# A routed decoder layer on one core: the final norm's shift moved from VectorE to ScalarE, groups placed two slots later, second table spread

## The chip, the cores and the metric

One core of a Trainium2 chip. The metric is the device time of one execution in microseconds (us), the median over runs; lower is better. Engines are named as in the profile: PE is TensorE (PEld its weight loads), DVE VectorE, ACT ScalarE, POOL GpSimd, SP SyncE, which only issues DMAs here.

## The reference

A post-norm decoder layer over 32 sequences of 256 tokens of width 256, in fp32: self-attention with 8 heads, cross-attention with 4 heads over 120 context rows, then a mixture of 8 experts with the two best per token. After each of the three the input is added and a layer norm without weights follows.

```python
x = _layernorm(x + self_attention(x))
x = _layernorm(x + cross_attention(x, ctx))
probs = softmax(x_flat @ router_w.T)
weights, indices = top_k(probs, 2)
hidden = relu(einsum('nc,ecf->nef', x_flat, w1))
out_all = einsum('nef,efc->nec', hidden, w2)
out = sum(take(out_all, indices) * weights[:, :, None], axis=1)
x = _layernorm(x + out)
```

## The kernel before

**Two stages.** In the first, 16 pairs of sequences run through both attentions and the router as a software pipeline. Each token's row is sent by an indirect DMA of GpSimd to the list of each of its two experts in DRAM (`expert_rows`). In the second, 71 slots of 256 rows each run through one expert. The lists of the first 14 pairs fill slots 0 to 17 (first table), all the rest slots 18 to 70 (second table). A table tells for each slot the row to load and the expert.

**One slot.** SP loads its rows (L600) as soon as the slot six before is done with its buffer. Then come three steps, each of which TensorE begins and ScalarE and VectorE end. rT: TensorE transposes the rows (L960), ScalarE rounds them (L1119) and the expert's w1 (L1125), VectorE writes the low parts of both (L1555, L1562), since each product is made of three products of rounded parts. up: 12 matmuls (L652), Relu on ScalarE (L1130), low part on VectorE (L1567). down: 12 matmuls (L652), then VectorE converts the row numbers to integers (L1574, into `bdest`) and adds the weighted result to half the input row (L1576, twice). GpSimd sends the two halves to `expert_results` by these row numbers (`b_send`, L1676).

**Groups.** The last norm runs over 16 groups of two sequences, `c_...` functions. SP loads the two results of each token (L627, one DMA for each sequence; the first is summed by VectorE, the second by GpSimd). VectorE sums half (L1598), GpSimd the other half (L1687). VectorE takes statistics (L1604 twice, L1610) and variance plus epsilon (L1612); GpSimd raises it to the power -1/2, here called the root (L1692). VectorE forms the shift, -mean x root (L1617), and ScalarE norms four tiles with it (L1149) and stores them (L1155).

**What sets the order.** The order of every engine in the first stage and up to slot 17 is written out by hand in lists (`DVE_TAIL` and others). From slot 18 on `b_passes` makes it: at step n an engine does rT of slot n, up of n - 1, down of n - 2 (GpSimd: the send of n - 2), and then the group work whose place is at most n. `PLACE[p]` is the place of group p: VectorE's sum stands at PLACE - 1, the two statistics at PLACE and PLACE + 1, mean and variance at PLACE + 2, the shift at PLACE + 3.5; GpSimd's sum at PLACE, its root at PLACE + 3; ScalarE's norms at PLACE + 4.2 and + 5.2, the store at + 6.2. Work whose place lies behind the last step is done in order after it. SP issues group p's loads at its step PLACE + 2 (or 71), where step n stands ahead of the row load of slot n, and first waits for the sends of all slots that group p needs (26 for the first group). Every engine works strictly in its order, so a wait holds up all that follows.

**The second table.** `late_tables` makes it on VectorE in three parts, 29 small operations of which each waits for the one before. The first part also gives the places for eight pad writes, which SP issues (L594) ahead of the table's own transfer (L605). Then come the row loads of slots 11 and on; this order of SP stands in `SP_TAIL`.

```python
PLACE = [max(EARLY + E + 3 + 3 * p, done_before(p) + 3) for p in range(C_GROUPS)]   # EARLY 18, E 8

("load", 10, None), ("padrows", 0, None), ("padrows", 1, None), ("tabload", 1, None), ("load", 11, None)
```

Of the kernel before, what the change touches and what calls it, by code (L numbers as in the profile page):

```python
# [25 lines left out]
I32 = mybir.dt.int32  # L26
# [6 lines left out]
P = 128  # L33
# [7 lines left out]
T = S // P  # L41
# [183 lines left out]
def build(nc, x, ctx_in, mask, w_qkv, b_qkv, w_proj, b_proj, w_q, w_kv, w_o, router_w, w1, w2, consts, out):  # L225
# [9 lines left out]
    with ExitStack() as stack:  # L235
# [125 lines left out]
        bdest = sb("bdest", [P, RING, T], I32)  # L361
# [15 lines left out]
        crstd = sb("crstd", [P, CQ, CB * T])  # L377
        cshift = sb("cshift", [P, CQ, CB * T])
# [50 lines left out]
        filled_ready = sem("filled_ready")  # L429
        tab_pad_ready = sem("tab_pad_ready")  # L430
# [95 lines left out]
        PLACE = [max(EARLY + E + 3 + 3 * p, done_before(p) + 3) for p in range(C_GROUPS)]  # L526
# [4 lines left out]
        def _(sp):  # L531
# [77 lines left out]
            def early_rows(n):  # L609
                if n == 0:  # L610
                    sp.wait_ge(ln1_var, PAIRS * NB)
                    sp.wait_ge(rows_sent, 16 * TT * TOPK * EARLY_PAIRS)
                    load_table(0)
                if n >= RING:
                    sp.wait_ge(bempty[4 + n % 2], (n - RING) // 2 + 2)
                load_rows(n, n % RING)
# [14 lines left out]
            for n in range(EARLY, USED + 1):  # L631
                while issued < C_GROUPS and (PLACE[issued] + 2 <= n or n == USED):
                    for k in range(SENDS):
                        sp.wait_ge(by_sent[k], 16 * T * len(range(k, done_before(issued), SENDS)))
                    for j in range(CB):
                        load_sums(issued, j)
                    issued += 1
                if n < USED:
                    sp.wait_ge(bempty[4 + n % 2], (n - RING) // 2 + 2)
                    load_rows(n, n % RING)  # L640
# [358 lines left out]
        def _(act):  # L999
# [127 lines left out]

            def b_up(g, s):
                act.wait_ge(bfull[2 + s % 2], HALF * g + s // 2 + 1)
                nc.scalar.activation(bhT[:, s % 2, 0, :], psum[2 + s % 3][:, :], ACT.Relu).then_inc(bhT_head, 1)  # L1130

# [12 lines left out]
            def c_norm(p, half):  # L1144
                q = p % CQ
                if half == 0:
                    act.wait_ge(cshift_ready, p + 1)
                for i in range(half * T, (half + 1) * T):
                    last = nc.scalar.activation(csum[:, q, i, :], csum[:, q, i, :], ACT.Identity,  # L1149
                                                bias=cshift[:, q, i:i + 1], scale=crstd[:, q, i:i + 1])  # L1150
                last.then_inc(cout_ready, 1)

            def c_store(p):
                act.wait_ge(cout_ready, 2 * p + 2)
                act.dma_start(out_groups[p], csum[:, p % CQ, :, :].rearrange("p (b t) c -> p b (t c)", b=CB))\  # L1155
                   .then_inc(cout_stored[p % CQ], 16)

            work = []
            for p in range(C_GROUPS):
                work += [(PLACE[p] + 4.2, lambda p=p: c_norm(p, 0)), (PLACE[p] + 5.2, lambda p=p: c_norm(p, 1)),  # L1160
                         (PLACE[p] + 6.2, lambda p=p: c_store(p))]
# [3 lines left out]
        def _(dve):  # L1165
# [404 lines left out]
            def b_down(g, s):  # L1570
# [3 lines left out]
                nc.vector.tensor_copy(bdest[:, s, :], bx[:, s, :, D + 1])  # L1574
# [31 lines left out]
            def c_mean(p):  # L1606
                q = p % CQ
                for i in range(CB * T):
                    dve.wait_ge(cstats_ready, p * (CB * T) + i + 1)
                    nc.vector.bn_aggr(cmv[:, q, i, :], cstats[:, q, i, :]).then_inc(cmv_ready, 1)  # L1610
                dve.wait_ge(cmv_ready, (p + 1) * (CB * T))
                nc.vector.tensor_scalar(cve[:, q, :], cmv[:, q, :, 1], 4.0 * EPS, None, ALU.add).then_inc(cve_ready, 1)  # L1612

            def c_shift(p):
                q = p % CQ
                dve.wait_ge(crstd_ready, p + 1)
                nc.vector.scalar_tensor_tensor(cshift[:, q, :], cmv[:, q, :, 0], -1.0, crstd[:, q, :], ALU.mult,  # L1617
                                               ALU.mult).then_inc(cshift_ready, 1)

            work = []  # L1620
            for p in range(C_GROUPS):
                work += [(PLACE[p] - 1, lambda p=p: c_sum(p)), (PLACE[p], lambda p=p: c_stats(p, 0)), (PLACE[p] + 1, lambda p=p: c_stats(p, 1)),
                         (PLACE[p] + 2, lambda p=p: c_mean(p)), (PLACE[p] + 3.5, lambda p=p: c_shift(p))]
# [3 lines left out]
        def _(pool):  # L1627
# [43 lines left out]
            def b_send(g, s):  # L1671
                pool.reg_mov(due, HALF * g + s // 2 + 2)
                pool.wait_ge(setup_done, 1)
                pool.wait_ge(bempty[4 + s % 2], due)
                for t in range(T):
                    pool.indirect_dma_start(results, bass.IndirectOffsetOnAxis(ap=bdest[:, s, t:t + 1], axis=0),  # L1676
# [12 lines left out]

            def c_root(p):  # L1690
# [4 lines left out]
            for p in range(C_GROUPS):  # L1695
                work += [(PLACE[p], lambda p=p: c_sum(p, 1)),
                         (PLACE[p] + 3, lambda p=p: c_root(p))]
# [47 lines left out]
```

## Time and profile before

| | us |
|---|---|
| median of 3 runs | 1229.24 (1228.33 to 1231.12) |
| profiled execution, its own time | 1229.41 |
| its span, first to last instruction | 1227.6 |
| busy: PE, DVE, ACT, POOL | 1050.0, 923.0, 829.9, 420.1 |
| first slot's rows loaded from | 879.1 |
| first group's loads issued | 1019.1 |

A line of a timeline gives the start, the length, the engine, the line of the kernel, the operation, the tiles (out<-in), the sizes, and the count of operations merged into it; in brackets follows the time that the engine stood idle before it and what ended that. Operations of one engine overlap at their ends, so what one costs in a row of them is the distance from its start to the next start. The buffers of several phases share memory and keep the name of the first: `sb_qk_area` holds the slot's rows and w1, `sb_w` also w1 itself and a slot's results, `sb_self_rows` the loaded rows, `sb_pads` the groups' sums, and `sb_a_rows`, `sb_x`, `sb_x2T`, `sb_qxT`, `sb_w` the groups' loaded results.

### The profile page before, as it was taken

The page shows a single profiled execution, that of the slowest core. Times are in us where ns is not written, and L with a number is a line of the kernel's source. Part 1 is how long each engine was busy: PE and PEld are TensorE (multiplying, and loading weights), DVE is VectorE, ACT ScalarE, POOL GpSimd, SP SyncE. Part 2 cuts the span into 40 slices and gives each one's busy share as a digit, 9 for nine tenths or more (in the row PEclk, how much of TensorE's full clock was granted, in tenths as well). Part 3 has the DMA queues.
Part 4 walks back from the last instruction along what each step waited for, and adds up shares of the span by engine and source line. Part 5 has one row for each costly group of instructions (what it writes and reads, how often), then busy time and mean ns, then how long its engine had stood idle before and what let it go on. Part 6 is the DMA issues. An engine that isn't in the chain of part 4 may idle for free.

```text
span 1227.6 us, 33347 instructions
## 1 busy us (share of the span) xinstructions
PE 1050.0 (86%) x10984; PEld 861.9 (70%) x10984; DVE 923.0 (75%) x2634; ACT 829.9 (68%) x2542; POOL 420.1 (34%) x418
## 2 busy tenths in 40 slices
PE   3357999999999999999999999996886998888881
PEld 2235676777767777677677776775675998888881
DVE  3536587787787877868678687787679887999993
ACT  1545778878888788887888878876453554555552
POOL 0001022331422304314133141341345555667674
PEclk9568999999999999999999999999898999999996
DMA  4041010110101101011011010110425556777764
GB/s 108 1 155 28 2 29 28 42 58 11 53 30 40 52 10 53 34 36 53 9 53 43 28 53 17 44 42 12 147 70 159 169 158 201 246 244 257 240 224 171
DMA packets 60101, 104.63 MB, mean 85 GB/s; under 512 B 14393, under 2 KB 23353, under 8 KB 60025
## 3 DMA queue, kind: packets, MB, share of 16 engines
q1 hardware_dynamic: 39560, 59.37, 15.8%
q0 software_dynamic: 12960, 35.54, 7.9%
q10 hardware_dynamic: 7504, 8.76, 2.2%
q8 instruction: 41, 0.67, 0.2%
q14 instruction: 36, 0.29, 0.1%
HBM read 55.50 MB, written 48.14 MB: 84 GB/s over the span
## 4 chain that ended last, share of the span: by engine, by line
PE 54%; DVE 22%; issue 8%; ACT 6%; DMA 4%; POOL 3%; DVEq 1%; SPq 1%; ACTq 0%; POOLq 0%
PE bank L652 30%; PE bank L712 4%; ACT bank L1044 3%; DVE sb_nmax L1264 3%; PE bank L861 3%; PE bank L775 3%; PE bank L742 2%; PE bank L891 2%; DVE sb_w L1576 2%; DVE sb_qk_area L1562 2%; POOL expert_results L1676 2%; PE bank L737 1%; DVE sb_cshift L1617 1%; PE bank L906 1%; PE bank L881 1%
## 5 line engine op out<-in xcount | busy, mean ns | idle before, releaser
L652 PE MATMUL bank<-sb_split_area 128*128 128x256 f32 (+1 forms) x1728 | 300.8, 327 | 16.1 <-DVE sb_split_area L1231 13.0
L652 PEld LDWEIGHTS bank<-sb_split_area 128*128 128x128 f32 x1728 | 252.8, 193 | 53.9 <-issue 20.5
L1044 ACT ACTIVATE bank<-bank,sb_nmax 128x256 f32<-128x256 f32 x512 | 231.5, 461 | 67.3 <-DVE sb_nmax L1264 67.3
L1668 POOL DMA_INDIRECT expert_rows<-sb_x,sb_place x128 | 126.3, 986 | 261.8 <-DVE sb_place L1461 225.6
L1676 POOL DMA_INDIRECT expert_results<-sb_w,sb_bdest x142 | 144.4, 1017 | 98.8 <-DVE sb_w L1576 73.2
L1264 DVE TENSOR_REDUCE sb_nmax<-bank 128x2 f32<-128x512 f32 x256 | 158.9, 684 | 8.8 <-PE bank L712 8.0
L1650 POOL TENSOR_TENSOR sb_rstd<-sb_var_eps,sb_minus_half 128x2 f32<-128x2 f32 x64 | 48.0, 752 | 336.5 <-DVE sb_var_eps L1319 336.5
L652 PE MATMUL bank<-sb_qk_area 128*128 128x256 f32 x852 | 126.2, 300 | 38.0 <-DVE sb_qk_area L1562 38.0
L1062 ACT ACTIVATE sb_w<-bank 128x512 f32<-128x512 f32 x256 | 133.1, 623 | 31.7 <-PE bank L742 31.7
L652 PEld LDWEIGHTS bank<-sb_qk_area 128*128 128x128 f32 x852 | 111.9, 200 | 44.3 <-DVE sb_qk_area L1562 44.2
L652 PE MATMUL bank<-sb_split_area,sb_bhT 128*128 x852 | 119.0, 291 | 2.4 <-DVE sb_bhT L1567 2.2
L652 PEld LDWEIGHTS bank<-sb_split_area,sb_bhT 128*128 128x128 f32 x852 | 112.4, 199 | 3.6 <-issue 3.5
L1044 ACT ACTIVATION_READ_ACCUMULATOR bank<-bank,sb_nmax 128x1 f32 x512 | 112.9, 220 | 0.0
L1099 ACT ACTIVATE bank<-bank,sb_nmaxx 128x120 f32<-128x120 f32 x256 | 86.4, 344 | 17.4 <-DVE sb_nmaxx L1359 17.4
L712 PE MATMUL bank<-sb_qk_area 32*128 32x256 f32 x1536 | 64.7, 300 | 25.0 <-ACT bank L1044 14.2
L1119 ACT CAST sb_qk_area<-bank 128x512 fp32r<-128x512 f32 x71 | 41.4, 583 | 62.2 <-PE bank L960 62.2
L712 PEld LDWEIGHTS bank<-sb_qk_area 32*128 32x128 f32 x1536 | 52.4, 190 | 42.8 <-issue 42.8
L1247 DVE SCALAR_TENSOR_TENSOR sb_qk_area<-bank,sb_bqk,sb_qk_area 128x512 fp32r<-128x512 f32 x64 | 45.5, 747 | 45.1 <-ACT sb_qk_area L1019 44.3
L1125 ACT CAST sb_qk_area<-sb_w 128x512 fp32r x71 | 44.1, 621 | 47.5 <-DVE sb_bhT L1567 37.0
L764 PE MATMUL bank<-sb_w,sb_self_rows 128*32 128x256 f32 x1024 | 70.2, 393 | 0.0
L742 PE MATMUL bank<-sb_qk_area 32*128 32x256 f32 x1536 | 67.9, 286 | 0.0
L1073 ACT CAST sb_split_area<-bank 128x512 fp32r<-128x512 f32 x64 | 37.3, 582 | 42.5 <-PE bank L906 23.7
(192 smaller groups left out, 2056.9 us busy)
## 6 DMA issues: line engine op xcount, KB each, us to landing
sb_self_rows<-expert_rows SPq DMA_DIRECT2D x71, 258.0 KB, 3.2
sb_self_rows<-in_x SPq DMA_DIRECT2D x16, 512.0 KB, 3.9
out<-sb_pads ACTq DMA_DIRECT2D x16, 512.0 KB, 3.1
sb_a_rows<-expert_results SPq DMA_DIRECT2D x12, 512.0 KB, 5.6
sb_w<-in_L_ffn_w SPq DMA_DIRECT2D x2, 2048.0 KB, 12.4
sb_x<-expert_results SPq DMA_DIRECT2D x8, 512.0 KB, 6.5
sb_ctx_tm<-in_ctx SPq DMA_DIRECT2D x16, 240.0 KB, 4.1
expert_results<-sb_w,sb_bdest POOLq DMA_INDIRECT x142, 3.8
```

Source lines behind the costliest of these rows:

```text
L652: mm = pe.matmul(dst, lhs(a, c), rhs(b, c), start=(c == 0 and a == b), stop=(c == C - 1 and a == 1))
L712: mm = pe.matmul(bank(("s", arg, r))[:, t * S:(t + 1) * S], qkT[rows, x, g, b * S + t * P:b * S + (t + 1) * P], qkT[rows, y, C + g, b * S: ...
L742: mm = pe.matmul(bank(("z", arg, r))[:, k * S:(k + 1) * S], qkT[rows, x, C + g, b * S + k * P:b * S + (k + 1) * P], qkT[rows, y, g, b * S: ...
L764: mm = pe.matmul(bank(use)[HD * r:HD * (r + 1), g * S:(g + 1) * S], v_sb[:, b * T + k, h * HD:(h + 1) * HD], pT[:, (b * G + g) % 2, r, k * ...
L1044: last = nc.scalar.activation(ps[:, t * S:(t + 1) * S], ps[:, t * S:(t + 1) * S], ACT.Exp, bias=nmax[:, b, t, h:h + 1], accum_out=esum[:, ...
L1062: nc.scalar.activation(pT[:, (b * G + g) % 2, r, :], bank(use)[:, :], ACT.Exp).then_inc(*freed(use))
L1099: last = nc.scalar.activation(ps[:, n * M:(n + 1) * M], ps[:, n * M:(n + 1) * M], ACT.Exp, bias=nmaxx[:, b, i, g, t:t + 1], accum_out=esum ...
L1247: nc.vector.scalar_tensor_tensor(qkT[:, 1, j, :], bank(("qk", j))[:, :], bqk[:, j:j + 1], qkT[:, 0, j, :], ALU.add, ALU.subtract).then_inc ...
L1264: nc.vector.tensor_reduce(nmax[:, b, :, R * g + r], bank(use)[:, :].rearrange("p (t s) -> p t s", t=T), AX.X, ALU.max, negate=True).then_i ...
L1650: nc.gpsimd.tensor_tensor(rstd[:, k, b * T:(b + 1) * T], var_eps[:, k, b * T:(b + 1) * T], minus_half[:, :], ALU.pow).then_inc(ready, 1)
L1668: pool.indirect_dma_start(lists, bass.IndirectOffsetOnAxis(ap=place[:, i, k:k + 1], axis=0), x2[:, k, i, :], None).then_inc(rows_sent, 16)
L1676: pool.indirect_dma_start(results, bass.IndirectOffsetOnAxis(ap=bdest[:, s, t:t + 1], axis=0), by[:, s % SENDS, t, :], None).then_inc(by_s ...
```

## The change

The conversion of the row numbers goes from VectorE's down step to ScalarE, behind the Relu of the up step (`b_dest`), with a wait for the send of the slot six before; SP waits for it ahead of a row load and GpSimd ahead of a send. VectorE's shift goes away: VectorE writes the negated mean (`cneg`), and ScalarE multiplies it by the root in four operations of one column each, ahead of the first half of the norms. All places are two slots later. The three parts of the second table stand apart in VectorE's order. GpSimd's group work passes through `behind`, which moves places 71 and 72 to 72. The last group's second half is normed by VectorE.

```diff
-    ("up", 6, None), ("rank", 0, 15), ("table2", 0, None), ("table2", 1, None), ("table2", 2, None),
-    ("down", 5, None), ("rT", 8, None), ("up", 7, None), ("down", 6, None), ("rT", 9, None), ("up", 8, None),
-    ("down", 7, None), ("rT", 10, None), ("up", 9, None), ("down", 8, None), ("rT", 11, None), ("up", 10, None),
+    ("up", 6, None), ("rank", 0, 15), ("down", 5, None), ("rT", 8, None), ("table2", 0, None),
+    ("up", 7, None), ("down", 6, None), ("rT", 9, None), ("table2", 1, None), ("up", 8, None), ("down", 7, None),
+    ("table2", 2, None), ("rT", 10, None), ("up", 9, None), ("down", 8, None), ("rT", 11, None), ("up", 10, None),
...
-        bdest = sb("bdest", [P, RING, T], I32)
+        bdest = sb("bdest", [P, SENDS, T], I32)
...
-        PLACE = [max(EARLY + E + 3 + 3 * p, done_before(p) + 3) for p in range(C_GROUPS)]
+        PLACE = [max(EARLY + E + 5 + 3 * p, done_before(p) + 3) for p in range(C_GROUPS)]
...
                     sp.wait_ge(bempty[4 + n % 2], (n - RING) // 2 + 2)
+                    sp.wait_ge(bdest_ready, n - RING + 1)
...
+            def b_dest(g, s):
+                n = g * RING + s
+                if n >= SENDS:
+                    act.wait_ge(by_sent[n % SENDS], (n // SENDS) * (16 * T))
+                nc.scalar.copy(bdest[:, n % SENDS, :], bx[:, s, :, D + 1]).then_inc(bdest_ready, 1)
+
             def b_up(g, s):
                 act.wait_ge(bfull[2 + s % 2], HALF * g + s // 2 + 1)
                 nc.scalar.activation(bhT[:, s % 2, 0, :], psum[2 + s % 3][:, :], ACT.Relu).then_inc(bhT_head, 1)
+                b_dest(g, s)
...
                 if half == 0:
-                    act.wait_ge(cshift_ready, p + 1)
+                    act.wait_ge(crstd_ready, p + 1)
+                    act.wait_ge(cneg_ready, p + 1)
+                    for i in range(CB * T):
+                        nc.scalar.activation(cshift[:, q, i:i + 1], cneg[:, q, i:i + 1], ACT.Identity,
+                                             scale=crstd[:, q, i:i + 1]).then_inc(cshift_ready, 1)
+                    act.wait_ge(cshift_ready, CB * T * (p + 1))
...
             for p in range(C_GROUPS):
-                work += [(PLACE[p] + 4.2, lambda p=p: c_norm(p, 0)), (PLACE[p] + 5.2, lambda p=p: c_norm(p, 1)),
-                         (PLACE[p] + 6.2, lambda p=p: c_store(p))]
+                work += [(PLACE[p] + 4.2, lambda p=p: c_norm(p, 0))]
+                if p + 1 < C_GROUPS:
+                    work += [(PLACE[p] + 5.2, lambda p=p: c_norm(p, 1))]
+                work += [(PLACE[p] + 6.2, lambda p=p: c_store(p))]
...
-                nc.vector.tensor_copy(bdest[:, s, :], bx[:, s, :, D + 1])
...
                 dve.wait_ge(cmv_ready, (p + 1) * (CB * T))
+                nc.vector.tensor_scalar(cneg[:, q, :], cmv[:, q, :, 0], -1.0, None, ALU.mult).then_inc(cneg_ready, 1)
                 nc.vector.tensor_scalar(cve[:, q, :], cmv[:, q, :, 1], 4.0 * EPS, None, ALU.add).then_inc(cve_ready, 1)
 
-            def c_shift(p):
-                q = p % CQ
+            def c_norm_last():
+
+                p, q = C_GROUPS - 1, (C_GROUPS - 1) % CQ
                 dve.wait_ge(crstd_ready, p + 1)
-                nc.vector.scalar_tensor_tensor(cshift[:, q, :], cmv[:, q, :, 0], -1.0, crstd[:, q, :], ALU.mult,
-                                               ALU.mult).then_inc(cshift_ready, 1)
+                for i in range(T, 2 * T):
+                    last = nc.vector.tensor_scalar(csum[:, q, i, :], csum[:, q, i, :], cmv[:, q, i, 0:1], crstd[:, q, i:i + 1],
+                                                   ALU.subtract, ALU.mult)
+                last.then_inc(last_half, 1)
...
-                         (PLACE[p] + 2, lambda p=p: c_mean(p)), (PLACE[p] + 3.5, lambda p=p: c_shift(p))]
+                         (PLACE[p] + 2, lambda p=p: c_mean(p))]
+            work += [(PLACE[-1] + 3, c_norm_last)]
...
                 pool.wait_ge(bempty[4 + s % 2], due)
+                pool.wait_ge(bdest_ready, g * RING + s + 1)
...
+            def behind(place):
+
+                return place if place < USED or place > USED + 1 else USED + 1
+
...
-                work += [(PLACE[p], lambda p=p: c_sum(p, 1)),
-                         (PLACE[p] + 3, lambda p=p: c_root(p))]
+                work += [(behind(PLACE[p]), lambda p=p: c_sum(p, 1)),
+                         (behind(PLACE[p] + 3), lambda p=p: c_root(p))]
```

## Rows read from the trace of the kernel before

**Rows 1.** TensorE's timeline ahead of the groups: start, us, line, operation, count
```profile
1010.42 1.67 PE L652 MATMUL bank<-sb_qk_area 128*128 128x256 f32 x12
...
1013.71 1.68 PE L652 MATMUL bank<-sb_qk_area 128*128 128x256 f32 x12
```

**Rows 2.** Windows, three periods: PE, PEld, DVE, ACT, POOL busy; clock; DMA share
```profile
1093.28:1131.23 37.95, 32.79 (x253) 31.37 (x253) 35.27 (x87) 21.34 (x39) 26.05 (x25) 0.96 0.75 252
```

**Rows 3.** VectorE's timeline in one period; in brackets idle time and its releaser
```profile
1093.28 1.27 DVE L1617 SCALAR_TENSOR_TENSOR sb_cshift<-sb_router_T,sb_crstd 128x4 f32<-128x4 f32 x1 [0.72 <-POOL sb_crstd L1692]
...
1095.23 0.67 DVE L1555 TENSOR_TENSOR sb_qk_area<-bank,sb_qk_area 128x512 fp32r<-128x512 f32 x1
1095.82 0.68 DVE L1562 TENSOR_TENSOR sb_qk_area<-sb_w,sb_qk_area 128x512 fp32r<-128x512 f32 x1
...
1097.02 0.28 DVE L1574 CAST sb_bdest<-sb_self_rows 128x2 int32<-128x2 f32 x1
1097.08 0.87 DVE L1576 SCALAR_TENSOR_TENSOR sb_w<-bank,sb_self_rows 128x256 f32<-128x256 f32 x2
1097.87 0.37 DVE L1610 BATCH_NORM_AGGREGATE sb_router_T<-sb_router_T 128x2 f32<-128x6 f32 x4
...
1098.35 0.69 DVE L1598 TENSOR_TENSOR sb_pads<-sb_x 128x512 f32<-128x512 f32 x1
...
1101.62 0.74 DVE L1604 BATCH_NORM_STATS2 sb_router_T<-sb_pads 128x6 f32<-128x256 f32 x2
```

**Rows 4.** GpSimd's timeline in the same period
```profile
1105.73 1.27 POOL L1687 TENSOR_TENSOR sb_pads<-sb_x2T 128x512 f32<-128x512 f32 x1
```

**Rows 5.** Timeline of all engines in an early pair
```profile
109.80 2.36 POOL L1644 TENSOR_TENSOR sb_self_rows<-sb_self_rows,sb_bproj 128x1024 f32<-128x1024 f32 x1 [4.95 <-DVE sb_var_eps L1319]
110.14 2.05 DVE L1279 TENSOR_TENSOR sb_nb<-sb_nmax,sb_lse 128x16 f32<-128x16 f32 x1 [0.48 <-ACT sb_lse L1055]
```

**Rows 6.** Timelines of VectorE and TensorE at the first group
```profile
1023.25 0.69 DVE L1598 TENSOR_TENSOR sb_pads<-sb_a_rows 128x512 f32<-128x512 f32 x1 [5.46 <-DMA sb_a_rows<-expert_results]
...
1025.20 2.93 PE L652 MATMUL bank<-sb_qk_area 128*128 128x256 f32 x12 [4.65 <-DVE sb_qk_area L1562]
```

**Rows 7.** Timelines of VectorE, TensorE, SP around the second table
```profile
927.08 1.74 DVE L1574 CAST sb_bdest<-sb_self_rows 128x2 int32<-128x2 f32 x1
...
946.65 0.21 DVE L1517 CAST sb_slot_int<-sb_slot_col 128x2 int32<-128x2 f32 x1
...
948.96 2.93 PE L652 MATMUL bank<-sb_qk_area 128*128 128x256 f32 x12 [9.40 <-DVE sb_qk_area L1562]
...
957.28 0.66 PE L960 MATMUL bank<-sb_const,sb_self_rows 128*128 128x128 f32 x4
...
954.40 4.82 SPq L600 DMA_DIRECT2D sb_self_rows<-expert_rows  x4
```

**Rows 8.** A small ScalarE operation by its line: ns, min/median/max
```profile
L1055 ACT ACTIVATE sb_lse<-sb_esum x32: 215/262/306, 42.6 to 839.1; 128x16 f32<-128x16 f32 x32
```

**Rows 9.** ScalarE's timeline at the last group
```profile
1222.21 2.07 ACT L1149 ACTIVATE sb_pads<-sb_pads,sb_cshift,sb_crstd 128x256 f32<-128x256 f32 x4 [1.62 <-DVE sb_cshift L1617]
```

**Rows 10.** SP's timeline; landings of all 32 group loads, of those into sb_qxT
```profile
1103.13 0.56 SPq L627 DMA_DIRECT2D sb_qxT<-expert_results  x1
...
DMA to landing us min/median/max: 3.6/6.5/7.9
...
DMA to landing us min/median/max: 3.6/6.1/6.9
```

**Rows 11.** Timelines of VectorE and GpSimd at the end of the slots
```profile
1199.24 0.37 DVE L1610 BATCH_NORM_AGGREGATE sb_router_T<-sb_router_T 128x2 f32<-128x6 f32 x4
...
1206.54 1.04 POOL L1692 TENSOR_TENSOR sb_crstd<-sb_cve,sb_chalf 128x4 f32<-128x4 f32 x1
```

**Rows 12.** SP's table and row loads by line: ns, first and last start
```profile
L605 SPq DMA_DIRECT2D sb_tab<-sb_slot_int x2: 825/874/923, 876.0 to 948.5; - x2
...
L600 SPq DMA_DIRECT2D sb_self_rows<-expert_rows x71: 337/338/877, 879.1 to 1181.7; - x71
```

More of the change, by code:

```diff
@@ L377, in build @@
         crstd = sb("crstd", [P, CQ, CB * T])
+        cneg = sb("cneg", [P, CQ, CB * T])
         cshift = sb("cshift", [P, CQ, CB * T])
@@ L429, in build @@
         filled_ready = sem("filled_ready")
+        bdest_ready = sem("bdest_ready")
+        last_half = sem("last_half")
+        cneg_ready = sem("cneg_ready")
         tab_pad_ready = sem("tab_pad_ready")
@@ L639, in _ @@
                     sp.wait_ge(bempty[4 + n % 2], (n - RING) // 2 + 2)
+                    sp.wait_ge(bdest_ready, n - RING + 1)
                     load_rows(n, n % RING)
@@ L1153, in c_store @@
             def c_store(p):
-                act.wait_ge(cout_ready, 2 * p + 2)
+                if p + 1 < C_GROUPS:
+                    act.wait_ge(cout_ready, 2 * p + 2)
+                else:
+                    act.wait_ge(cout_ready, 2 * p + 1)
+                    act.wait_ge(last_half, 1)
                 act.dma_start(out_groups[p], csum[:, p % CQ, :, :].rearrange("p (b t) c -> p b (t c)", b=CB))\
@@ L1159, in _ @@
             for p in range(C_GROUPS):
-                work += [(PLACE[p] + 4.2, lambda p=p: c_norm(p, 0)), (PLACE[p] + 5.2, lambda p=p: c_norm(p, 1)),
-                         (PLACE[p] + 6.2, lambda p=p: c_store(p))]
+                work += [(PLACE[p] + 4.2, lambda p=p: c_norm(p, 0))]
+                if p + 1 < C_GROUPS:
+                    work += [(PLACE[p] + 5.2, lambda p=p: c_norm(p, 1))]
+                work += [(PLACE[p] + 6.2, lambda p=p: c_store(p))]
             b_passes([b_rows_T, b_up, None], work)
@@ L1674, in b_send @@
                 pool.wait_ge(bempty[4 + s % 2], due)
+                pool.wait_ge(bdest_ready, g * RING + s + 1)
                 for t in range(T):
-                    pool.indirect_dma_start(results, bass.IndirectOffsetOnAxis(ap=bdest[:, s, t:t + 1], axis=0),
+                    pool.indirect_dma_start(results, bass.IndirectOffsetOnAxis(ap=bdest[:, (g * RING + s) % SENDS, t:t + 1], axis=0),
                                             by[:, s % SENDS, t, :], None).then_inc(by_sent[s % SENDS], 16)
```

## The prediction, made before the changed kernel was run

> **What bounds the kernel now.** I read the busy time by stretches first, then the stretch of the groups engine by engine, then the two places where TensorE stands still for longest. Before the groups start, TensorE sets the pace: the twelve matmuls of one slot's up step start 3.29 us after those of the slot before, each set taking 1.67 us [rows 1]. From there to the end of the slots the pace falls to 12.65 us per three slots (a period), a third of the stretch in [rows 2], in which VectorE is busy 35.27 of 37.95 us and TensorE 32.79. Three slots at 3.29 would be 9.9. So VectorE bounds this stage. Its own order shows why [rows 3]: in every period the shift L1617 costs 0.72 us of waiting for GpSimd's root, then 1.27 us of its own, for 128x4 elements. It cannot proceed because GpSimd's sum L1687 follows directly on the root and is running when the shift is due; the two last equally long, 1.27 us [rows 4]. The same thing shows far from here: a 128x16 subtraction of two SBUF tensors took 2.05 us and ended when GpSimd's addition beside it did [rows 5]. So a VectorE operation with two SBUF inputs that is due while GpSimd adds large tensors stands until GpSimd ends.
>
> Two standstills come on top. VectorE waits 5.46 us for the first group's load, TensorE 4.65 us behind it, and TensorE's next twelve matmuls take 2.93 us [rows 6]. And TensorE waits 9.40 us while VectorE builds the second table [rows 7].
>
> **The change, part by part.** The sum is made against the profiled execution: 1229.41 us, of which 1227.6 are span. It lies 0.2 us above the median of the runs, so the forecast needs no correction. About 0.2% is what a measurement of this kernel can tell from no change.
>
> Row numbers to ScalarE. VectorE gives up its conversion L1574 in each slot. Pipelined it holds up the next operation by 0.06 us (start to start in [rows 3]) while it lasts 0.28; between these I take 0.08 each, 0.25 us per period, as the distance is what counts on a busy engine. ScalarE gains three small operations per period, and four for the shift. The nearest row is a 128x16 ScalarE operation of 0.26 us [rows 8]; the other end is a norm over 256 columns, four of which take 2.07 us, or 0.52 each [rows 9]. I take 0.26, the closer in size: 1.8 us per period beside the 7.1 us (21.34 over three) that ScalarE is busy now [rows 2]. That is 8.9, under VectorE's new sum below, so it costs nothing; if that cover fails, the next slot's rounding of w1 is late, VectorE's L1562 behind it, then TensorE. The new waits: ScalarE waits for the send of the slot six back, with its norms and the next slot's copies queued behind. VectorE waits for the same send today, less than a slot later, and never idles for it: zero. SP's wait ahead of a row load and GpSimd's ahead of a send are for a conversion that ran before the down step for which both wait anyway: zero, but for an instruction each.
>
> The shift. VectorE loses 0.72 + 1.27 = 1.99 us per period and gains the negated mean: 0.1, as five small operations of mean and variance take 0.48. What is left of VectorE's period from [rows 3]: per slot 0.59 (rows' low part), 1.20 (w1's and the hidden layer's) and 0.79 (down), 2.58 in all, times three is 7.74; twice the statistics at 0.68 (from the shift's end, 1094.55, to the next operation shown), 1.36; mean, variance and negation 0.58; the group's sum 0.6. Together 10.3 us. But the time that L1617 lost to GpSimd does not vanish with it. Counted from the statistics at 1101.62, the w1 step of the second slot is due 0.68 + 2.58 + 0.68 + 0.59 = 4.53 us later, and GpSimd's sum runs from 4.11 to 5.38 us after them [rows 3, 4]. L1562 has two SBUF inputs, so I let it stand 0.85 us: **11.1 us per period**. The ends are 0 (it slips in ahead) and 1.27 (a whole sum). The Trainium skill (SBUF — State Buffer, "Who interferes with whom") says that a VectorE instruction with two SBUF inputs contends with a GpSimd one that reads SBUF, and that whichever issues first keeps the port pair to its end; the trace agrees where GpSimd was first (2.05 us in [rows 5]). By that rule the period is 11.1 us with GpSimd first and 10.3 with L1562 first; no run here shows the second order yet.
>
> The next limit is the loading of groups. SP issues a load 4.78 us after VectorE began the sum of the group before (1098.35 to 1103.13 in [rows 3, 10]); 0.1 of that goes with the conversion. A load lands after 3.6 to 7.9 us, median 6.5, and those that VectorE alone waits for are like the 6.1 at the median of one buffer [rows 10]. So 4.68 + 6.5 = 11.2 us per period. The two limits are nearly equal, and now one is late, now the other: I take 11.3.
>
> Two slots later. PLACE becomes 31 + 3p for all sixteen groups. The first sum stands two slots further on, 6.6 us at 3.29, more than the 5.46 that it waits, while its load goes out as soon as the same 26 slots have been sent. The standstill goes. VectorE's stretch, from the end of slot 26's down (1023.25 - 5.46 = 1017.79 [rows 6]) to that of slot 68's (1199.24 [rows 11]), is now 181.5 us. It becomes 2 x 3.29 + 40 x 11.3 / 3 = 157.3: **-24.2 us**.
>
> The second table. Spreading it fills TensorE's 9.40 us with up and down steps. But SP's queue puts the table's transfer ahead of slot 11's row load, and slot 11's transposes, at 957.28, wait for that load already today (issued 954.40) [rows 7]. The last table step ends at 946.86. In the new order three down steps, two hidden-layer steps and two rounds of rows and w1 come ahead of its end: 3 x 0.79 + 2 x 0.6 + 2 x 1.19 = 6.0 us later. Against that, the conversion at 927.08 stands 1.74 us behind GpSimd's copy [rows 7] and is gone from VectorE; of this I take 1.0, as steps of TensorE and ScalarE bound the gate chain between (ends 0 and 1.7). Table ready at 951.9. For the first table the first row load followed 3.1 us after its transfer's start, 876.0 to 879.1 [rows 12], with nothing else queued; now 7.5 pass from the table's end to the load, since pad writes stand in the queue. 951.9 + 3.1 = 955.0, against 954.40: 0.6 later. TensorE then stands for almost 9 us before slot 11 rather than before slot 8, and its slow restart, 2.93 for 1.67 in one set and part of the next, is no longer covered by the wait for slot 11: 1.8 (ends 0 and 2.5). Together **+2.4 us**; ends -1 and +4.
>
> The tail. The function that holds GpSimd's group work behind the last sends acts only on places 71 and 72; with 31 + 3p no place or place + 3 is either, so it does nothing. But with PLACE moved, the root (1.04) and sum (1.27) that stand between the last two slots' sends [rows 11, 4] fall before both, partly into idle time: between 0 and -2.4, I take **-1.5**. The last group's split norm saves two of four operations, about 1.0 of 2.07 [rows 9], and the four shift operations ahead of it cost 4 x 0.26, as much again: 0.
>
> Sum: -24.2 + 2.4 - 1.5 = -23.3; 1229.4 - 23.3 = **1206.1 us**.
>
> **The rivals.** First, the blocking falls the other way: L1562 starts before GpSimd's sum, and what comes second waits. The 0.4 us between the two starts (4.1 against 4.5) speak against it; for it, that GpSimd gets one wait more ahead of each send. VectorE's period is then 10.3, the load's 4.68 + 6.1 = 10.8: 40/3 x 0.5 less, 1199.4 us. Chance 0.17.
>
> Second, the loads get slower as the same bytes pass in less time (the DMA share is 0.75 already [rows 2]). Half-way from the median of 6.5 to the longest of 7.9, the period is 4.68 + 7.2 = 11.9: 8 us more, 1214.1. For it: bursts of load, store and sends coincide; against it: the rows in question already stem from such bursts. Chance 0.18.
>
> Third, slower than before: ScalarE becomes the bound. Its seven new operations stand in order between a slot's Relu and the next slot's copies, the shift's four before a wait for themselves. The gain of 23.3 is used up at a period of 11.3 + 23.3 x 3 / 40 = 13.05; ScalarE reaches that when each takes (13.05 - 7.1) / 7 = 0.85 us, more than the 0.52 of a norm. At 0.95 the period is 13.75 and the time 1239. Chance 0.08, spread over sizes: 0.04 slower than before, 0.02 about equal, 0.02 still faster.
>
> **How the numbers follow.** My forecast (1200 to 1211) gets 0.57. The range of 1195 to 1219 takes in the first two rivals and the ends of the table and the tail, and leaves the third out. Faster 0.94 (0.57 + 0.17 + 0.18 + 0.02), same 0.02, slower 0.04.
>
> **What would show it.** No L1617; a period of about 11.3 between GpSimd's roots; one L1562 in three lengthened to about 1.5 us beside GpSimd's sum; a first group's sum without idle time; TensorE standing before slot 11's transposes for 8 us or more, ended by its row load; no group work between the last two slots' sends; ScalarE's small operations near 0.26 us. It is wrong if the period stays above 12, if slot 11 does not wait, or if ScalarE's copy of w1 ends VectorE's idle time.

## The result: 1222.9 us, a gain of 6.4 us where 23.3 were forecast

The changed kernel takes 1222.88 us (median of five runs, 1220.67 to 1223.71) against 1229.31 us before. The ratio is 0.9948, with a 95% interval of 0.9934 to 0.9963. So it is faster, but 3.9 us above the upper end of the range. Its profiled run took 1220.67 us, the lowest of the five, with a span of 1218.8 us; the parts below are taken from that run.

The stage of the groups comes first. These are busy times by windows; the columns are those of [rows 2].

```profile
1041.80:1079.20 37.40, 31.60 (x246) 30.42 (x246) 30.82 (x79) 23.74 (x59) 26.27 (x24) 0.95 0.71 242
1079.20:1117.00 37.80, 33.42 (x262) 32.23 (x261) 31.22 (x80) 25.74 (x62) 26.01 (x24) 0.95 0.75 250
1117.00:1154.50 37.50, 31.90 (x247) 30.57 (x246) 30.86 (x79) 23.89 (x59) 26.28 (x24) 0.95 0.75 257
```

Three periods still take 37.4 to 37.8 us, where [rows 2] have 37.95. VectorE's busy time fell by 4.05 us in the second window (31.22 for 35.27) and by 4.4 in the others, as a change that takes work off it should do, but the stage did not get shorter by that. VectorE now idles. What it idles for stands in its timeline, here from one slot's last steps through the same place that [rows 3] show:

```profile
1092.83 0.68 DVE L1586 TENSOR_TENSOR sb_qk_area<-sb_w,sb_qk_area 128x512 fp32r<-128x512 f32 x1
1093.42 0.68 DVE L1591 SCALAR_TENSOR_TENSOR sb_bhT<-bank,sb_bhT 128x512 fp32r<-128x512 f32 x1
1094.02 0.87 DVE L1599 SCALAR_TENSOR_TENSOR sb_w<-bank,sb_self_rows 128x256 f32<-128x256 f32 x2
1097.01 0.75 DVE L1627 BATCH_NORM_STATS2 sb_router_T<-sb_pads 128x6 f32<-128x256 f32 x2 [2.12 <-POOL sb_pads L1716]
```

and GpSimd's timeline beside it:

```profile
1092.41 0.96 POOL L1705 DMA_INDIRECT expert_results<-sb_w,sb_bdest  x1 [1.23 <-issue]
1093.67 0.96 POOL L1705 DMA_INDIRECT expert_results<-sb_w,sb_bdest  x1 [0.31 <-issue]
1094.65 1.05 POOL L1725 TENSOR_TENSOR sb_crstd<-sb_cve,sb_chalf 128x4 f32<-128x4 f32 x1
1095.68 1.30 POOL L1716 TENSOR_TENSOR sb_pads<-sb_x 128x512 f32<-128x512 f32 x1
...
1107.55 1.04 POOL L1725 TENSOR_TENSOR sb_crstd<-sb_cve,sb_chalf 128x4 f32<-128x4 f32 x1
```

The shift is gone, and 2.12 us of waiting stand in its place. The statistics of a group's second half (L1627) need the sum that GpSimd forms (L1716). It runs behind two sends and the root of the group before, and ends at 1096.98; the statistics begin at 1097.01. In the kernel before, the same statistics came directly behind the shift and found that sum just finished. These are the sum beside the shift of [rows 3] (the one in [rows 4] belongs to the next period) and the statistics:

```profile
1093.23 1.30 POOL L1687 TENSOR_TENSOR sb_pads<-sb_x 128x512 f32<-128x512 f32 x1
...
1094.56 0.75 DVE L1604 BATCH_NORM_STATS2 sb_router_T<-sb_pads 128x6 f32<-128x256 f32 x2
```

The sum ended at 1094.53, the shift at 1094.55, and the statistics began at 1094.56: the shift had been held to the very moment at which the statistics could begin. One grouped row says how often the new wait happens in the changed kernel, VectorE's idle time ahead of the statistics from 1040 to 1180 us (total and number of waits):

```profile
L1627 DVE BATCH_NORM_STATS2 sb_router_T<-sb_pads x44: 407/416/430, 1041.7 to 1173.5; 128x6 f32<-128x256 f32 x44
...
  POOL sb_pads L1716: 23.5, 11
```

That is once in every period, 2.14 us on average. The roots give the period: the twelve of this window run from 1044.8 to 1183.2 us, 12.58 us each.

```profile
L1725 POOL TENSOR_TENSOR sb_crstd<-sb_cve,sb_chalf x12: 1040/1044/1052, 1044.8 to 1183.2; 128x4 f32<-128x4 f32 x12
```

The other steps can be read directly. The second table, from TensorE's timeline and SP's:

```profile
947.10 1.72 PE L658 MATMUL bank<-sb_split_area,sb_bhT 128*128 x12 [2.21 <-DVE sb_bhT L1591]
957.72 1.11 PE L966 MATMUL bank<-sb_const,sb_self_rows 128*128 128x128 f32 x4 [8.90 <-DMA sb_self_rows<-expert_rows]
958.49 2.91 PE L658 MATMUL bank<-sb_qk_area 128*128 128x256 f32 x12
...
951.55 0.83 SPq L609 DMA_DIRECT2D sb_tab<-sb_slot_int  x1
954.83 4.04 SPq L604 DMA_DIRECT2D sb_self_rows<-expert_rows  x4
```

TensorE's 9.40 us before slot 8 [rows 7] are now 8.90 us before slot 11, ended by its row load, issued at 954.83. The granted clock is 0.5 from 952.4 to 962.7 us, which is the lower of its two levels (1.2 GHz): it fell while TensorE stood idle (from 948.82) and rose again while it worked (from 957.72), and the first twelve matmuls take 2.91 us.

The first group's standstill is gone: its sum starts right behind the down step, at 1026.89, where [rows 6] show 5.46 us of idle time.

```profile
1026.10 0.88 DVE L1599 SCALAR_TENSOR_TENSOR sb_w<-bank,sb_self_rows 128x256 f32<-128x256 f32 x2
1026.89 0.68 DVE L1621 TENSOR_TENSOR sb_pads<-sb_a_rows 128x512 f32<-128x512 f32 x1
```

By the ends of the down steps the span divides as follows: to slot 26, 1020.4 us (before 1017.8); from there to slot 68, 172.7 (181.5); from there to the end, 25.7 (28.4). That is 2.6 us more, 8.8 and 2.7 less, 8.9 in all beside 8.8 by the spans. Of the 8.8 in the middle, 5.46 are the first group's standstill. An estimate for most of the rest: two slots at 3.29 us [rows 1] in place of 12.65 / 3 = 4.22 make 1.9, and 40 slots at 12.58 / 3 in place of 12.65 / 3 make 0.9; some 0.5 us stay open. The medians differ by less than this execution, 6.4 us.

### The profile page after: what moved, and what is told of

Its sections match the earlier page's. It is cut to its first block and busy times, and to the rows that moved or that the text cites. A ratio compares the mean times of both kernels' runs of the same rounds, so it can differ in the third digit from the quotient of the medians.

```text
span 1218.8 us, 33493 instructions
## 1 busy us (share of the span) xinstructions
PE 1047.6 (86%) x10984; PEld 859.7 (71%) x10984; DVE 900.2 (74%) x2565; ACT 846.9 (69%) x2675; POOL 421.6 (35%) x418
## 5 line engine op out<-in xcount | busy, mean ns | idle before, releaser
L658 PE MATMUL bank<-sb_qk_area 128*128 128x256 f32 x852 | 123.0, 295 | 23.0 <-DVE sb_qk_area L1586 23.0
L658 PEld LDWEIGHTS bank<-sb_qk_area 128*128 128x128 f32 x852 | 109.1, 195 | 28.8 <-DVE sb_qk_area L1586 28.7
```

The lines of the kernel that those rows point to most:

```text
L658: mm = pe.matmul(dst, lhs(a, c), rhs(b, c), start=(c == 0 and a == b), stop=(c == C - 1 and a == 1))
```

## The experiments

Theory: the second statistics' wait for GpSimd's sum took the place of the shift's wait, since both ended when that sum did. Rivals: the sums of VectorE's or ScalarE's own work were too small; the loads set the pace; what held the shift beside GpSimd's sum now holds something else. Each run is compared with the kernel before, run on the same chip in the same batch. Differences between experiments are differences of medians.

**GpSimd's sum one slot earlier.** The wait should go, with all else as changed.

```
-  work += [(behind(PLACE[p]), lambda p=p: c_sum(p, 1)),
+  work += [(behind(PLACE[p] - 1), lambda p=p: c_sum(p, 1)),
```

> The changed kernel with GpSimd's sum of a group one step earlier (PLACE - 1 instead of PLACE); nothing else moves. Theory A: the period is now set by VectorE's second statistics, which wait for GpSimd's sum, which stands behind two sends and the root; the sum then is ready more than 3 us before the statistics want it, their idle time (2.1 us per period now) goes, and the period falls from 12.55 to 10.4 to 11.4 us; time 1201 to 1209 us, ratio to the kernel before 0.977 to 0.984. Theory B: something else (the group loads, GpSimd's own load, DMA) holds the period at 12.4 and the idle time only shows there; it turns up in front of another operation, and the time stays within 3 us of 1222.9. With A, L1562's counterpart is blocked by GpSimd's sum only if it falls due inside it; I expect it to fall due after the sum's end and stay at 0.68 us.

Measured: 1200.8 us (1195.71 to 1205.01, the profiled run being the slowest), ratio 0.9762 [0.9731, 0.9793]. The statistics no longer wait, as one place in VectorE's timeline and GpSimd's shows:

```profile
1120.25 1.30 POOL L1716 TENSOR_TENSOR sb_pads<-sb_a_rows 128x512 f32<-128x512 f32 x1
...
1123.09 0.87 DVE L1599 SCALAR_TENSOR_TENSOR sb_w<-bank,sb_self_rows 128x256 f32<-128x256 f32 x2
1123.87 0.74 DVE L1627 BATCH_NORM_STATS2 sb_router_T<-sb_pads 128x6 f32<-128x256 f32 x2
```

The sum ends 2.3 us before they are due. From 1045.2 to 1179.2 us thirteen roots stand 11.17 us apart. This one line is worth 22 us, and the theory stands. Not every period was smooth: where a group's load was late, GpSimd's sum moved and held up the low part of w1 (L1586, 1.82 us at 1084.77), and TensorE, after 3.24 us without work behind it, was granted 0.5 from 1087.3 to 1090.7.

**The same line in the kernel before.**

```
-  work += [(PLACE[p], lambda p=p: c_sum(p, 1)),
+  work += [(PLACE[p] - 1, lambda p=p: c_sum(p, 1)),
```

> The kernel before with GpSimd's sum one step earlier, and no other part of the change. Theory A: the shift no longer meets GpSimd's sum, so it lasts 0.15 instead of 1.27 us, but it still waits about 0.7 us for the root; the period falls from 12.65 to about 11.3 to 11.6; time 1212 to 1217 us, ratio 0.986 to 0.990. If so, most of what can be had in this stage comes from the place of GpSimd's sum and less than half from taking the shift off VectorE. Theory B: within 3 us of 1229.3.

Measured: 1230.23 us, ratio 1.001 [1.0, 1.0021]: nothing gained, and the expectation missed. VectorE's timeline, with GpSimd's sum, shows why:

```profile
1088.63 1.75 DVE L1574 CAST sb_bdest<-sb_self_rows 128x2 int32<-128x2 f32 x1
...
1095.26 0.16 DVE L1617 SCALAR_TENSOR_TENSOR sb_cshift<-sb_router_T,sb_crstd 128x4 f32<-128x4 f32 x1 [0.72 <-POOL sb_crstd L1692]
...
1089.04 1.30 POOL L1687 TENSOR_TENSOR sb_pads<-sb_x 128x512 f32<-128x512 f32 x1
```

The shift now takes 0.16 us for 1.27. But the sum has met another operation: the conversion of two row numbers per partition takes 1.75 us and ends 0.04 us after the sum. The blocking moved; it was not removed.

**The conversion back on VectorE, sum early.** This tests that reading in the changed kernel.

```
-  b_dest(g, s)
...
+  nc.vector.tensor_copy(bdest[:, s % SENDS, :], bx[:, s, :, D + 1]).then_inc(bdest_ready, 1)
```

> GpSimd's sum one slot earlier, as in the run of 1200.8 us, and the conversion of the row numbers back on VectorE, ahead of the slot's last addition. Theory A (the conversion was blocked by GpSimd's sum in the old kernel with the sum moved alone, which is why that one gained nothing): some conversions take 1.3 to 1.8 us beside GpSimd's sum, the period is 11.8 to 12.6 us, and the time 1209 to 1219 us. Theory B (the conversion costs what the prediction took, 0.25 us per period, wherever the sum stands): 1202 to 1206 us.

Measured: 1218.68 us, ratio 0.991 [0.9891, 0.9928], 17.9 us slower than with the conversion on ScalarE; the period is 11.93 us (thirteen roots, 1050.3 to 1193.5).

```profile
1081.00 1.75 DVE L1597 CAST sb_bdest<-sb_self_rows 128x2 int32<-128x2 f32 x1
...
1080.43 0.96 POOL L1705 DMA_INDIRECT expert_results<-sb_w,sb_bdest  x1 [0.30 <-issue]
1081.42 1.30 POOL L1716 TENSOR_TENSOR sb_pads<-sb_a_rows 128x512 f32<-128x512 f32 x1
```

So the move of the conversion, which the prediction priced at 0.25 us per period, is worth some 18 us by the medians once the sum is early. Between the two profiled executions it is 14.1 us (1219.08 and 1205.01), of which the twelve periods make 9.1.

**The shift back on VectorE**, once with the sum where the change has it, once with the sum early.

```
-  for i in range(CB * T):
-      nc.scalar.activation(cshift[:, q, i:i + 1], cneg[:, q, i:i + 1], ACT.Identity,
-                           scale=crstd[:, q, i:i + 1]).then_inc(cshift_ready, 1)
...
+  nc.vector.scalar_tensor_tensor(cshift[:, q, :], cmv[:, q, :, 0], -1.0, crstd[:, q, :], ALU.mult,
+                                 ALU.mult).then_inc(cshift_ready, 1)
...
+  (PLACE[p] + 2, lambda p=p: c_mean(p)), (PLACE[p] + 3.5, lambda p=p: c_shift(p))]
```

> The changed kernel with the shift as one small operation on VectorE again (GpSimd's sum where the change has it). Theory A (the shift's wait and the second statistics' wait are one wait for the end of GpSimd's sum, so moving the shift away is worth almost nothing by itself): 1222 to 1227 us, ratio 0.994 to 0.998; shift about 1.3 us, statistics without a wait behind it, period 12.4 to 12.9 us. Theory B (moving the shift did gain, and something else took 17 us): 1235 us or more.

> GpSimd's sum one slot earlier, as in the run of 1200.8 us, and the shift on VectorE again. Theory A (with the sum out of the way the shift costs its own 0.16 us and a wait of up to 0.7 us for the root, so the shift's move is worth 2 to 12 us once the sum is early): 1203 to 1213 us, period 11.3 to 12. Theory B (the shift on VectorE is what costs, wherever the sum stands): 1218 to 1226 us. Theory C (the shift is free on VectorE too): 1199 to 1202 us.

Measured: 1220.09 us, ratio 0.9936 [0.992, 0.9951], for the first; 1210.05 us, ratio 0.9853 [0.9835, 0.9871], for the second. The first ends a little below the expected range, and its interval overlaps the changed kernel's. VectorE's rows of the first:

```profile
1096.96 1.28 DVE L1635 SCALAR_TENSOR_TENSOR sb_cshift<-sb_router_T,sb_crstd 128x4 f32<-128x4 f32 x1 [0.84 <-POOL sb_crstd L1725]
1098.25 0.75 DVE L1622 BATCH_NORM_STATS2 sb_router_T<-sb_pads 128x6 f32<-128x256 f32 x2
```

0.84 of waiting and 1.28 of the shift make 2.12 us, the very wait that the changed kernel has ahead of the statistics. The period is the same, 12.58 us over twelve roots (1046.0 to 1184.4). In the second run the shift takes 0.16 us behind a wait of 0.87 us (at 1093.37) to 1.14 us, and thirteen roots stand 11.73 us apart where they had 11.17 without it. The four runs make a square: with the sum late, moving the shift gains nothing (1220.1 us with it on VectorE, 1222.9 without); with the sum early it gains 9.2 us (1210.05 and 1200.8).

**The second statistics later.** Instead of an earlier sum, a later use.

```
-  (PLACE[p] + 1, lambda p=p: c_stats(p, 1)),
+  (PLACE[p] + 1.9, lambda p=p: c_stats(p, 1)),
```

> The changed kernel with VectorE's second statistics one step later, next to the mean; GpSimd's order is untouched. Theory A: the sum is ready by then, the 2.1 us of idle time go, period 10.4 to 11.4 us, time 1201 to 1210, ratio 0.977 to 0.985; VectorE's w1 step then falls due about when GpSimd's sum starts, so if two SBUF inputs are blocked as the shift was, it is this run that shows one w1 step in three longer than 0.68 us, or GpSimd's sum longer than 1.28. Theory B: within 3 us of 1222.9.

Measured: 1210.2 us, ratio 0.985 [0.9833, 0.9866]; thirteen roots from 1048.3 to 1189.0, 11.73 us each. The statistics do not wait, but VectorE's low part of w1 now meets the sum:

```profile
1096.49 1.54 DVE L1586 TENSOR_TENSOR sb_qk_area<-sb_w,sb_qk_area 128x512 fp32r<-128x512 f32 x1 [0.51 <-ACT sb_qk_area L1131]
...
1096.18 1.30 POOL L1716 TENSOR_TENSOR sb_pads<-sb_x 128x512 f32<-128x512 f32 x1
```

1.54 us for 0.68: the blocking of 0.85 us that the prediction took for L1562 is there, 0.86 us, as soon as the wait ahead of it is not. With it come 0.51 us of waiting for ScalarE's copy of w1.

**The table.** Its old order alone.

```
-  ("up", 6, None), ("rank", 0, 15), ("down", 5, None), ("rT", 8, None), ("table2", 0, None),
+  ("up", 6, None), ("rank", 0, 15), ("table2", 0, None), ("table2", 1, None), ("table2", 2, None),
...
```

> Only the second table's three steps go back to their old, close order. Theory A (the prediction's step: spreading costs 2.4 us, because the table's end, and slot 11's row load behind it, come later than the filled gap is worth): faster than the changed kernel by 1.5 to 3.5 us, 1219.5 to 1221.5 us, ratio to before 0.992 to 0.9935, where the changed kernel has 0.9948; TensorE waits about 9 us before slot 8 instead of before slot 11, and the down step of slot 10 ends near 965. Theory B (filling TensorE's gap pays): 1224 to 1227 us. Theory C (the wait before slot 11 ends at the same moment either way): within 0.8 us of 1222.9.

Measured: 1218.51 us, ratio 0.9911 [0.9898, 0.9925]. By medians the old order is 4.4 us faster; in the traces slot 10's down step ends at 965.0 us here and at 967.7 in the changed kernel, 2.7 us. So the spread costs time, as forecast; how much lies between these two.

**Row loads ahead of the table.** If slot 11's row load is what waits, it can go first.

```
-  ("load", 10, None), ("padrows", 0, None), ("padrows", 1, None),
-  ("tabload", 1, None), ("load", 11, None), ("load", 12, None), ("load", 13, None), ("load", 14, None),
+  ("load", 10, None), ("load", 11, None), ("load", 12, None),
+  ("padrows", 0, None), ("padrows", 1, None), ("load", 13, None), ("load", 14, None), ("tabload", 1, None),
```

> The changed kernel with SP issuing the row loads of slots 11 and 12 ahead of the pad writes, and of 13 and 14 ahead of the table's transfer. The prediction's step (TensorE waits before slot 11 because that load is queued behind the table): the 8.9 us wait goes; TensorE then waits 3 to 5 us for VectorE's w1 of slot 10, behind the last table part, and the slow restart (1.8 us) is gone or shorter; time 1214 to 1218 us, ratio 0.987 to 0.991. Rival: the table's work on VectorE bounds this stretch in any case; the wait only changes its name, and the time stays within 2 us of 1222.9.

Measured: 1215.05 us, ratio 0.9892 [0.987, 0.9914]. TensorE's timeline: the wait is shorter and no longer for a load.

```profile
949.76 0.60 PE L966 MATMUL bank<-sb_const,sb_self_rows 128*128 128x128 f32 x4
954.20 2.72 PE L658 MATMUL bank<-sb_qk_area 128*128 128x256 f32 x12 [3.84 <-DVE sb_qk_area L1586]
```

Slot 10's down step ends at 963.0 us, 4.7 earlier. With the loads first, the spread order comes out the better one, as the next two show.

**Sum early and loads first, and the same with the old order of the table.** The edits are those above, together.

> GpSimd's sum one slot earlier, and the row loads of slots 11 and 12 ahead of the pad writes, 13 and 14 ahead of the second table's transfer. Theory A (the two act in different stretches and add up: 22 and 8 us off the changed kernel): 1190 to 1196 us, ratio 0.968 to 0.973. Theory B (with the sum earlier the group stage waits for sends and loads, which do not start earlier when the rows do): 1197 to 1202 us.

> As the run of 1192.8 us, with the second table's steps close together again. Theory A (spreading costs time only because slot 11's row load waits behind the table on SP's queue; with the loads ahead of it the spread fills TensorE's gap and pays): slower than 1192.8 us by 0.5 to 3 us, 1193 to 1196 us, slot 10's down step near 965 where that run has 963.3. Theory B (the close order gains its 4.4 us here too): 1187 to 1190 us.

Measured: 1192.84 us (1190.63 to 1201.87), ratio 0.9724 [0.9697, 0.9752], for the first; 1197.19 us (1196.2 to 1200.93), ratio 0.9762 [0.9744, 0.978], for the second. The gains of the earlier sum and of the earlier loads add up. The close order of the table, faster by 4.4 us in the changed kernel, is slower by 4.4 us here. In the traces slot 10 ends at 965.0 instead of 963.3, 1.7 us later, and the two intervals just overlap, so the size is uncertain. As far as these runs show it, the sign of the table's step hangs on what else stands in SP's queue.

**Groups' loads one row load earlier, on top of that.**

```
-  while issued < C_GROUPS and (PLACE[issued] + 2 <= n or n == USED):
+  while issued < C_GROUPS and (PLACE[issued] + 1 <= n or n == USED):
```

> As the run of 1192.8 us (sum one slot earlier, row loads first), and SP issues each group's load one row load earlier. Theory A (what is left of that run's group stage is VectorE's own work; it waited only 1.2 us in all for group loads): within 2 us of it, 1190.5 to 1194.5 us. Theory B (SP now stands longer for the sends ahead of a group's load, with row loads queued behind): 1196 to 1205 us. Theory C (the loads still set the pace in some periods): 1185 to 1189 us.

Measured: 1189.67 us (1188.5 to 1192.45), ratio 0.9687 [0.9673, 0.97]. The median lies between what theories A and C expected, and the interval touches that of the run before, so whether this edit gains by itself stays open; its roots are 10.44 us apart (1041.5 to 1166.8) for 10.56 (1039.5 to 1166.2). It is the fastest version made: 33 us below the changed kernel, and 38 below the kernel before in the same batch.

**The places back by two slots.**

```
-  PLACE = [max(EARLY + E + 5 + 3 * p, done_before(p) + 3) for p in range(C_GROUPS)]
+  PLACE = [max(EARLY + E + 3 + 3 * p, done_before(p) + 3) for p in range(C_GROUPS)]
```

> Only the groups' places go back by two slots (29 + 3p). Theory A (the two slots are what removed the first group's standstill): VectorE waits some 5 us again for the first group's load and TensorE behind it, slower than the changed kernel by 4 to 7 us, 1227 to 1230 us, ratio to before 0.998 to 1.001. Theory B (a standstill at the start is given back later, since sends and loads of groups set the pace anyway): within 1.5 us of 1222.9.

Measured: 1228.43 us, ratio 0.9989 [0.9979, 0.9999], 5.5 us slower than the changed kernel. The first group's sum waits for its load again:

```profile
1028.02 0.69 DVE L1621 TENSOR_TENSOR sb_pads<-sb_a_rows 128x512 f32<-128x512 f32 x1 [5.50 <-DMA sb_a_rows<-expert_results]
```

So the two slots alone are worth nearly as much as the whole change nets. That is a net: the spread table takes 2.7 us (traces) to 4.4 (medians) of what the rest gains. The tail has no part in the 5.5 us: from the end of slot 68's down step it takes 25.2 us here and 25.7 in the changed kernel.

## Why the prediction was wrong, step by step

**The step that failed is VectorE's new period.** "VectorE loses 0.72 + 1.27 = 1.99 us per period" counted both as gone, and the sum of 10.3 us that followed held only the operations of VectorE itself. It took account of what GpSimd's sum would block next (L1562), but not of who waits for that sum. The list of work says it: the statistics of the second half are entered at PLACE + 1, directly behind the place of the shift, and they wait for the sum that stopped the shift. The forecast passed them on the way to L1562 with their 0.68 us and no wait. By its own figures they are due 0.68 + 2.58 = 3.26 us after the first half's, and the sum ends at 5.38: a wait of 2.12 us, which is what the timeline shows. Two things released at one moment had been read as one. The wait is 2.14 us per period, a little more than what was taken away, and the period stayed at 12.58 us. The prediction had named this itself as what would make it wrong ("if the period stays above 12").

With that one number replaced, its own formula gives 2 x 3.29 + 40 x 12.58 / 3 = 174.3 us for slots 26 to 68, measured 172.7; and with 181.5 - 174.3 = 7.2 in place of 24.2, the sum is 1229.4 - 7.2 + 2.4 - 1.5 = 1223.1 us, where the median is 1222.9. That it comes so near is partly luck: against the profiled execution, 2.2 us under the median, the three parts are 1.6, 0.2 and 1.2 off (measured -8.8, +2.6 and -2.7).

**VectorE's own 10.3 us** are borne out: in the run with the early sum and early loads, eight of twelve periods last 9.9 to 10.5 us, and VectorE is busy 131.17 of 133.60 us. TensorE is busy 130.09 us of the same stretch, so with the wait gone the two engines are nearly level.

```profile
1029.20:1162.80 133.60, 130.09 (x1066) 126.16 (x1065) 131.17 (x332) 99.19 (x248) 107.47 (x102) 1.00 0.86 291
```

**The blocking of L1562** did not show in the changed kernel, where VectorE stands waiting while the sum runs. It came as sized (0.86 us for 0.85) where the statistics stood later. Which of the two comes first, the first rival's question, decided nothing here.

**The loads** (11.2 us per period, median landing 6.5 us) set no pace in the changed kernel: up to slot 68 each group's data lay ready when VectorE came. With the sum early they came near to it: in the run of 1200.8 us six of the first thirteen first halves landed about 0.1 us or less before VectorE began their sum, and it waited 4.8 us in all. In the run of 1192.8 us they landed sooner than the prediction took, so that the limit was 4.7 + 5.1 = 9.8 us, under VectorE's period. The landings of that run:

```profile
DMA to landing us min/median/max: 3.5/5.1/6.6
```

So the issue was sized rightly (4.7 us after VectorE's sum, for 4.68) and the landing too long by 1.4. The second rival, slower loads, is not borne out: the median landing is 6.3 us in the changed kernel, 5.9 and 5.1 in these two faster runs, for 6.5 before.

**ScalarE**, the third rival, is not the bound. The four shift operations take 0.85 us together and a conversion 0.18, where 0.26 each were taken; the busy time of ScalarE in three periods rose from 21.34 us to between 23.74 and 25.74 and stays under VectorE's.

```profile
1095.94 0.18 ACT L1138 CAST sb_bdest<-sb_self_rows 128x2 int32<-128x2 f32 x1
1096.02 0.85 ACT L1163 ACTIVATE sb_cshift<-sb_cneg,sb_crstd 128x1 f32<-128x1 f32 x4
1096.90 1.09 ACT L1167 ACTIVATE sb_pads<-sb_pads,sb_cshift,sb_crstd 128x256 f32<-128x256 f32 x2
```

**The two slots** were right: the standstill of 5.46 us is gone and comes back with them (5.50).

**The table** was right in its mechanism and near in size: +2.4 forecast, +2.6 by slot 10's down step (967.7 for 965.1), row load issued at 954.83 for 955.0 forecast, 8.90 us of standstill for "almost 9". The run with the old order alone gives 2.7 by the traces and 4.4 by the medians.

**The tail** was right in its direction and mis-sized: -1.5 forecast, 25.7 for 28.4 us measured, -2.7. The root and the sum stand at 1196.10 and 1197.13 now, ahead of slot 69's sends, which slot 70's follow 0.30 us later. But that they stand ahead need not be what counts: in the run with the places back they stand behind all sends (the last send at 1211.46, the root at 1212.44), and the tail is as short, 25.2 us. What both runs share is that root and sum no longer part the last two slots' sends; no run tests that alone. The split norm with its shift operations, put at 0, gains about 0.3 us by the timelines: from the last root's end to the last store's issue it is 2.03 us (1213.63 to 1215.66), where it was 2.34 (1221.97 to 1224.31).

**The conversion** was priced for the place where the sum stood (0.25 us per period). That its move matters far more with an early sum was not seen.

## What to carry to other kernels

When a stalled operation is taken off an engine, look at what stands directly behind it and ask what that waits for: if it is released by the same event, the stall is only renamed. Ask then where the releasing operation stands on its own engine, and move that; here one place earlier for GpSimd's sum was worth 22 us with shift and conversion both away from VectorE, 10 us with the shift still there, and nothing in the kernel before, which has both there. And an edit's sign can hang on another: the spread table lost time behind SP's queue as it stood (2.7 to 4.4 us), and came out ahead (1.7 to 4.4) with the row loads moved up.

## What the runs showed of the hardware that was not expected

How long a small VectorE operation is held beside GpSimd's sum did not follow its size. A conversion of 128x2 elements took up to 1.99 us, as this row of the run with the conversion back on VectorE has it (minimum, median and maximum in ns), and 0.17 at the median; the 128x4 shift took 1.28 us beside the sum and 0.16 without. In both kinds of case VectorE ended within 0.04 us of GpSimd's sum. The 128x512 low part of w1, in the run with the later statistics, ended 0.55 us after it (1098.03 and 1097.48).

```profile
L1597 DVE CAST sb_bdest<-sb_self_rows x71: 147/169/1991, 908.7 to 1193.6; 128x2 int32<-128x2 f32 x71
```

The conversion has one SBUF input only. The Trainium skill (SBUF — State Buffer, "Who interferes with whom") says that a cast can take the port pair that VectorE shares with GpSimd, in a two-port mode, and that whichever issues first keeps it. That the conversion is held agrees with the first half, though no row shows the mode. The second half is not plain in these rows: the conversion began at 1081.00, 0.42 us before the recorded start of the sum (1081.42), and was held to the sum's end all the same. But GpSimd was not idle then: the send directly ahead of the sum ran from 1080.43 to 1081.39, and so it was in all twelve conversions of the group stage that were held. Conversions of the same stage that met a send without a sum behind it took 0.15 to 0.31 us. Which of the two held the conversion first stays open.

A case in which VectorE was first, the order that the prediction had no row for, stands in the run of 1192.8 us. The low part of w1 began 0.34 us before the sum and kept its 0.68 us; the sum took 1.49 us for 1.30. In the run of 1200.8 us the same order gave 0.68 and 1.51 us.

```profile
1066.57 0.68 DVE L1586 TENSOR_TENSOR sb_qk_area<-sb_w,sb_qk_area 128x512 fp32r<-128x512 f32 x1
...
1066.91 1.49 POOL L1716 TENSOR_TENSOR sb_pads<-sb_a_rows 128x512 f32<-128x512 f32 x1
```

GpSimd's root, a power over 128x4 elements of 1.04 us, did not hold the low part of w1. In the run of 1192.8 us that operation, with two SBUF inputs, began during a root three times and kept its usual time; in the run of 1189.7 us it did so six times.

```profile
1104.04 0.69 DVE L1586 TENSOR_TENSOR sb_qk_area<-sb_w,sb_qk_area 128x512 fp32r<-128x512 f32 x1
...
1103.55 1.04 POOL L1725 TENSOR_TENSOR sb_crstd<-sb_cve,sb_chalf 128x4 f32<-128x4 f32 x1
```
